# Layer norms that signal part by part, and a plain second-norm copy behind the scaled one

## What was changed

Three edits. The four instructions of a norm each signal, and each transpose waits for its own part. In the second norm (j = 2) the power for the scaled kind is taken first and alone, the one for the plain kind once the scaled copy is done; the plain copy into `z` becomes a step `z2` of its own between `route_a` and `route_b`. The four order strings are new, 621 steps become 623 (one more for each tile); their digits are left out here.

```diff
-    steps = [("res0", 0), ("ln_stats", 2)] + late + [("ln_apply", 2), ("T", 2), ("gate", 0), ("route_a", 0),
+    steps = [("res0", 0), ("ln_stats", 2)] + late + [("ln_apply", 2), ("T", 2), ("gate", 0), ("route_a", 0), ("z2", 0),
                                                      ("route_b", 0), ("route_c", 0)]
...
+        rstd2_ready = sems("rstd2_ready")
...
-                    pe.wait_ge(z_ready[t], j)
                     src = tz if j == 2 else z[t]
                     for s in range(SUBS):
+                        pe.wait_ge(z_ready[t], SUBS * (j - 1) + s + 1)
                         mm = pe.transpose(BANK[b][:, P * s:P * s + P], src[:, s, :], ident[:, :])
...
-            def layer_norm(dst, src, kind, t):
+            def layer_norm(dst, src, kind, t, part_done=None):
                 for s in range(SUBS):
                     ins = dve.tensor_scalar(dst[:, s, :], src[:, s, :], mv[t][:, s, 0:1], rs[t][:, kind, s:s + 1],
                                             ALU.subtract, ALU.mult)
+                    if part_done is not None:
+                        ins.then_inc(part_done, 1)
...
-                        dve.wait_ge(rstd_ready[t], j)
+                        dve.wait_ge(rstd2_ready[t], 1)
                         if t:
                             wait_full(dve, 4, "T", 2, 0)
-                        layer_norm(tz, src, 1, t).then_inc(z_ready[t], 1)
-                    dve.wait_ge(rstd_ready[t], j)
-                    if j == 3:
-                        dve.wait_ge(x1z_ready[t], 1)
-                    layer_norm(z[t], src, 0, t).then_inc(z2_ready[t] if j == 2 else z_ready[t], 1)
+                        layer_norm(tz, src, 1, t, z_ready[t])
+                    else:
+                        dve.wait_ge(rstd_ready[t], j)
+                        if j == 3:
+                            dve.wait_ge(x1z_ready[t], 1)
+                        layer_norm(z[t], src, 0, t, z_ready[t])
+                elif name == "z2":
+                    dve.wait_ge(rstd_ready[t], 2)
+                    layer_norm(z[t], x_at[t], 0, t).then_inc(z2_ready[t], 1)
...
-                    kinds = 2 if j == 2 else 1
-                    pool.tensor_tensor(rs[t][:, 0:kinds, :], vv[t][:, 0:kinds, :], minus_half[:, 0:kinds, :],
-                                       ALU.pow).then_inc(rstd_ready[t], 1)
+                    if j == 2:
+                        pool.tensor_tensor(rs[t][:, 1, :], vv[t][:, 1, :], minus_half[:, 1, :],
+                                           ALU.pow).then_inc(rstd2_ready[t], 1)
+                    else:
+                        pool.tensor_tensor(rs[t][:, 0, :], vv[t][:, 0, :], minus_half[:, 0, :],
+                                           ALU.pow).then_inc(rstd_ready[t], 1)
...
                 elif name == "ln_apply" and j == 2:
+                    pool.wait_ge(z_ready[t], 2 * SUBS)
+                    pool.tensor_tensor(rs[t][:, 0, :], vv[t][:, 0, :], minus_half[:, 0, :],
+                                       ALU.pow).then_inc(rstd_ready[t], 1)
+                elif name == "z2":
                     pool.wait_ge(z2_ready[t], 1)
```

More of the change, by code:

```diff
@@ L191 @@
            + [of(t, second_experts(t)) for t in range(TILES)] + [of(1, [("w21s", p) for p in range(SUBS)])])
[L194 to L200, removed]
@@ L203 @@
[L203 to L209, removed]
@@ L212 @@
[L212 to L218, removed]
@@ L221 @@
[L221 to L227, removed]
+MERGE = ("000000000000000100000001000000001100000000016000010011011110001021021221122012211211116122222612"
+         "111122222211122222222211222221122222021110222222221122222222212120022121221131330303333230300333"
+         "330330031033333303003000031033336333303310030303333333130333330333333303301333130001104414444144"
+         "141414030144444444444444444144044440441414444444444444444444444144444444441144444441144444441444"
+         "444444444411414144444141444444444444444444144444144444114444411444155454545515555515551545155555"
+         "555555555555555555555555555555555555555555555555555555555555555555555555555555555555555555455555"
+         "55555555555555555555555555545555555555555555555")
@@ new lines @@
+MERGE_VECTOR = ("000000000000000000000010000000010100001000011000000101110010100210212012121120221112211212221211"
+         "012122212222212122122211122211222222212121222222222222620111222211622102222211031033301103361333"
+         "303333303333430003333300300330330333033033033033333003333033330333330330310330313330141044410141"
+         "440440441441444444441444441444464444444444444444441444144444144444441444444441441444444444444444"
+         "414444144144144144454114144444444444414444444114444444414444144114415454451555155455555555555555"
+         "555555555515555555555555555555555555555555555555555555555555555555555555555555555555555554555555"
+         "50555555555555545555555555555555555555555555555")
@@ new lines @@
+MERGE_SCALAR = ("000000000000000000100000000000001000000000101011001010110001211100201011212122212112222121211222"
+         "221221121221212202221221212212222212122212122212221121222222201211210133023302120112330033333333"
+         "230300303000331333333003030303303033033303333333033303033303333333031300034414340341011313403414"
+         "464166444444041444444144444440444444444444144414444444444444114444414444644444444411444444444414"
+         "414444141414144444441444444444144414444444141414444444444144411151555545515515554554455555555455"
+         "555455545555555455555555555555555555554555555555555555555555455555555555555555555555555555555555"
+         "55555555555555555555555555555555555555555555555")
@@ new lines @@
+MERGE_GPSIMD = ("000000300000000000000001110010000010000000000010010110021201010120110010222222221211221111002221"
+         "221212121102111222121222222221212221222212121122222102122223222224112420141031323143133134233333"
+         "033233433323130333330300343330043301330330403030003340334334304303030334143440430343434431334030"
+         "440444116661414144344444414434434414414444444444414444444444444441431444010444444444444144464444"
+         "114144411444444040444444444440444414404455511015541454444444514114155545555555545554555555555555"
+         "555445555454555555455555555555555555555151555555555155555155555555554155555555555555551155555555"
+         "55555555555555555555555555555555555555455555555")
@@ L1334, in _ @@
                         pool.wait_ge(loaded["rows"], 16)
-                    pool.wait_ge(z_ready[t], j)
+                    pool.wait_ge(z_ready[t], SUBS * j)
                     pool.tensor_tensor(x_at[t][:, :, :], x_at[t][:, :, :], bo.unsqueeze(1).to_broadcast([P, SUBS, D]),
```

## The program it belongs to

```python
x = x + xattn0(layernorm(x), ctx)       # 8 heads of 64
x = x + ffn0(layernorm(x))              # scaled by rsqrt(mean(z*z)+eps)*scale, top 4 of 16 experts, SwiGLU
x = x + xattn1(layernorm(x), ctx, ctx)  # 16 heads of 8
x = x + ffn1(layernorm(x))              # top 2 of 8 experts, silu
```

## Where the time went without the edit

| | before |
|---|---|
| median of 3 runs | 279.16 us (279.05 to 280.54) |
| the profiled execution's own time | 278.94 us |
| its span, slowest core | 277.4 us (cores 275.1 to 277.4) |
| PE busy | 260.2 us (94%) |
| DVE busy | 211.3 us (76%) |
| ACT busy | 197.4 us (71%) |
| POOL busy | 149.3 us (54%) |
| chain that ended last | PE 69%, DVE 15%, issue 7%, ACT 6%, POOL 2% |

### One profiled run, no edit

One profiled execution on the slowest core, in us unless ns is written; L12 is line 12 of the kernel. 1 busy time (PEld: TensorE's weight loads), 2 busy tenths in 40 slices (PEclk: granted clock), 3 DMA queues, 4 the chain that ended last, 5 costly groups with the idle time before them and its releaser, 6 DMA issues.

```text
span 277.4 us, 6496 instructions; the slowest of 8 cores (275.1 to 277.4 us)
## 1 busy us (share of the span) xinstructions
PE 260.2 (94%) x1837; PEld 196.0 (71%) x1837; DVE 211.3 (76%) x555; ACT 197.4 (71%) x470; POOL 149.3 (54%) x123
## 2 busy tenths in 40 slices
PE   7999798999999998989999898999999899999994
PEld 3743474546788766677788676987787597888784
DVE  0627768787878798997989988958875876578895
ACT  2576859999766557577977558987977249886760
POOL 2125115596676625705265237376867408999850
PEclk9999999999999999979999999999999999999999
DMA  6999400000000000000000000021101001900001
GB/s 191 262 343 331 158 0 2 0 1 4 1 2 0 4 1 0 4 0 2 2 1 4 0 2 1 4 77 40 38 22 22 2 0 31 231 9 1 2 38 38
DMA packets 3985, 12.99 MB, mean 47 GB/s; under 512 B 464, under 2 KB 864, under 8 KB 3440
## 3 DMA queue, kind: packets, MB, share of 16 engines
q1 hardware_dynamic: 3952, 12.59, 15.5%
HBM read 12.03 MB, written 0.56 MB: 45 GB/s over the span
## 4 chain that ended last, share of the span: by engine, by line
PE 69%; DVE 15%; issue 7%; ACT 6%; POOL 2%; DVEq 1%; ACTq 0%; POOLq 0%
PE ps L589 9%; PE ps L593 7%; PE ps L590 7%; PE ps L743 7%; PE ps L861 5%; PE ps L846 4%; PE ps L849 4%; PE ps L847 4%; PE ps L646 3%; PE ps L786 3%; ACT ex L936 3%; PE ps L693 3%; DVE x_at L1242 2%; PE ps L797 2%; PE ps L598 2%
## 5 line engine op out<-in xcount | busy, mean ns | idle before, releaser
L1363 POOL TENSOR_TENSOR work<-work 128x512 f32<-128x512 f32 x32 | 40.9, 1283 | 37.8 <-ACT work L982 37.7
L998 ACT ACTIVATE work<-ps 128x512 f32<-128x512 f32 x64 | 38.2, 598 | 9.2 <-PE ps L593 7.7
L1242 DVE SCALAR_TENSOR_TENSOR x_at<-ps,r,x_at 128x128 f32<-128x128 f32 x128 | 35.9, 343 | 4.4 <-PE ps L743 3.5
L743 PEld LDWEIGHTS ps<-w,work 128*128 128x128 f32 x256 | 33.2, 195 | 7.2 <-issue 5.5
L743 PE MATMUL ps<-w,work 128*128 128x128 f32 x256 | 35.6, 284 | 0.9 <-POOL work L1363 0.9
L517 POOL TENSOR_TENSOR s_lo<-work,s_hi 128x512 fp32r<-128x512 f32 x16 | 20.7, 1296 | 17.4 <-ACT s_hi L1003 14.6
L1252 DVE SCALAR_TENSOR_TENSOR work<-work,ps 128x512 f32<-128x512 f32 x32 | 21.4, 683 | 8.7 <-ACT work L998 8.5
L979 ACT ACTIVATE work<-work 128x512 f32<-128x512 f32 x32 | 20.3, 634 | 10.8 <-DVE work L1229 10.7
L1003 ACT ACTIVATE s_hi<-work 128x512 fp32r<-128x512 f32 x33 | 21.0, 637 | 9.0 <-PE ps L849 4.4
L1229 DVE TENSOR_SCALAR work<-ps,packed 128x512 f32<-128x512 f32 x32 | 23.6, 741 | 3.5 <-PE ps L593 3.5
L1260 DVE SCALAR_TENSOR_TENSOR work<-work,ps 128x512 f32<-128x512 f32 x32 | 21.5, 681 | 6.0 <-ACT work L998 4.4
(11 more groups left out here) (210 smaller groups left out, 667.1 us busy)
## 6 DMA issues: line engine op xcount, KB each, us to landing
work<-w SPq DMA_DIRECT2D x1, 2048.0 KB, 16.0
w_sb<-w SPq DMA_DIRECT2D x1, 2048.0 KB, 24.3
kp<-r_rows SPq DMA_DIRECT2D x7, 256.0 KB, 6.6
Cw<-r_rows SPq DMA_DIRECT2D x5, 256.0 KB, 4.5
work<-w10T SPq DMA_DIRECT2D x1, 1024.0 KB, 10.4
w<-w20T SPq DMA_DIRECT2D x1, 1024.0 KB, 18.1
ex<-qk SPq DMA_DIRECT2D x1, 512.0 KB, 4.0
ctx_t<-ctxT SPq DMA_DIRECT2D x2, 256.0 KB, 7.8
```

Source lines behind the costliest of these rows:

```text
L743: mm = pe.matmul(BANK[b][:, P * s:P * s + P], s0[:, j % 3, P * s:P * s + P], w20[:, j, :], start=True, stop=True, skip_group_check=True)
L998: act.activation(s1t[:, j % 6, :] if t else th1[:, j % 2, :], BANK[b], ACT.Tanh, scale=0.5).then_inc(th1_ready[t], 1)
L1242: ins = dve.scalar_tensor_tensor(out=x_at[t][:, s, :], in0=BANK[yb][:, P * s:P * s + P], scalar=r0[t][:, s, j:j + 1], in1=x_at[t][:, s, :] ...
L1363: pool.tensor_tensor(s0[:, j % 3, :], s0[:, j % 3, :], g0[:, j % 3, :], ALU.mult).then_inc(s0_ready[t], 1)
```

## Timing with the edit

The kernel now needs 0.82% more time.

The changed kernel takes 281.66 us (median of 12 runs, 281.19 to 284.18); the kernel before, timed beside it, 280.35 us (12 runs). The ratio is 1.0082, 95% interval [1.0052, 1.0111]: slower by 0.8%. In a later session the same pair gave 1.0078 [1.0042, 1.0114].

The account below looks back on a forecast made before the run. It took the kernel to be near TensorE's own pace (PE busy 94%), with gains only where PE stands. Power 0.6 plus parts 0.8, plain copy zero, made 1.4 us: 279.16 to 277.8 us, 8 in 10 between 275.6 and 280.6.

Parts of the forecast that it names:

- The power: Second norm, tile 1: a power over one kind, 1.02 us not 1.65, starts tz earlier; counted 0.6 us.
- The parts: Second norm, tile 1: with a signal per part, three of four transposes run under the norm; counted 0.8 us.
- The plain copy in tile 0: Behind route_a it misses GpSimd's subtraction, freeing 2 us of VectorE; nothing on PE's path waited, so zero.
- The order tables: New step orders: no row prices them, so they only widen the range both ways.
- The other side: Tile 1: plain copy's 1.1 us and table-moved steps lengthen the first weighted sum's chain; 280.8 us; slower by over 0.5%: 0.21.

Follow-up runs that it names:

- most of the chain cleared: Changed kernel with tile 0's third norm, tile 1's expert 1 eviction and tile 1's plain copy moved out of tile 1's route chain; 281.72 us, ratio 1.0070.
- the kernel with the exponential early: The kernel with most of the chain cleared, plus tile 1's route exponential (route_b) moved ahead of expert 2 on ScalarE; ratio 1.0052 [1.0025, 1.0079].

## Afterwards

### Why the prediction was wrong

It said 277.8 us, faster, between 275.6 and 280.6; the kernel took 281.66 us, 0.8% slower than the kernel before beside it (280.35). Of the 3.9 us between, 1.2 are the base: the prediction started from 279.16 us, the median of three runs, and twelve gave 280.35. The other 2.7 us are the change, forecast as a gain of 1.4 and measured as a loss of 1.3.

**The main cause** is the new place of a few steps between 94 and 118 us, where tile 1's route, the steps that pick its experts, meets tile 0's third norm. From the statistics of tile 1's second norm to the maximum of tile 0's second scores, the median core took 23.95 us instead of 21.24. VectorE's chain from the gate's product to the first weighted sum of tile 1 grew from 4.40 to 9.36 us, because a norm of tile 0, a second expert eviction and the plain copy now stand in it and four GpSimd operations collide with it; and TensorE waited 1.0 and 1.75 us at products of tile 1 with tile 0's transposes queued behind them. Nine moves in that stretch alone put back the order of before for these steps and set tile 1's plain copy ahead of the chain, with all else of the change kept (signals by part, split powers, the tables elsewhere). The kernel then took 279.23 us, ratio 0.9969 [0.9946, 0.9993] instead of 1.0078, and the stretch 21.67 us.

On cores whose clock did not fall the moves show apart: 278.9 us as changed; 277.6 with most of the chain cleared on VectorE and GpSimd; 276.0 with the transposes ahead of the products on TensorE as well (and the exponential ahead on ScalarE, which alone changed nothing); 275.5 in the kernel before. In the kernel's own time the first of these gained nothing (281.72 us against 281.51): TensorE still stood 1.95 us at a product, and on some cores its clock fell right behind.

In tile 1 of the kernel before, the power of the second norm ended at 97.83 us, and VectorE was in the second of two weighted sums until 98.4 (start, us, engine, line, form, [idle before it]):

```profile
97.30 1.13 DVE L1242 SCALAR_TENSOR_TENSOR x_at<-ps,r,x_at 128x128 f32<-128x128 f32 x4 [0.17 <-DVE x_at L1242]
```

Point by point:

- *The power, 0.6 us.* It said that the scaled copy, tz, starts 0.63 us earlier because the power takes 1.02 us instead of 1.65. The power does, but in tile 1 tz was not waiting for it; it started at 98.34 us, behind that sum. With the norm's change alone under the old tables tz came no earlier, 4.1 us behind the statistics in both. The new tables move one of the sums behind tz, and only then does the power count: tz starts 3.76 us behind the statistics with the old norm and 3.13 with the new one, which is the forecast 0.63. Even that does not reach the gate's product: with the nine moves it comes 12.2 us behind the statistics, as in the kernel before, since VectorE has other steps queued ahead of it. The step took a row's duration for a wait, without looking at what the waiting engine did.
- *The parts, 0.8 us.* Right as a mechanism: TensorE's waits for tz and z are gone from its list. With the norm's change alone under the old tables tile 1's gate product came 0.4 us earlier (11.8 us behind the statistics instead of 12.2), which was lost in the chain behind it. In the changed kernel it comes 9.4 us behind them, but only because tile 0's third norm, an eviction and the plain copy now stand behind it; with these back ahead it is 12.2 again.
- *The plain copy in tile 0, zero.* The collision went as forecast: 3.17 us became 1.11, though another step met the same subtraction. That it counts for nothing is not shown: from tile 0's statistics to tile 1's the norm's change alone took 54.4 us (53.8 before), together with the new tables 53.2, and no run tells the copy's part in it.
- *The order tables, priced at zero.* This is the step that failed: "no row that prices them", and so counted at nothing but width. The full diff holds the new orders, and the trace of before holds which steps stand between `route_a` and the first sum; to weave both and read what comes in between would have shown the norm and the evictions in the chain. Alone, with the norm as it was, the tables made the kernel 3.3% slower, part of it by a lower clock. Tile 1's plain copy was left out of the sum as well, though named: with it between the route's steps the stretch above was 1.6 us longer than before under the old tables, and in the cleared order 1.9 us longer than with it ahead of them.
- *The other side, 280.8 us.* The mechanism named there is the one that ran: the plain copy in the route chain, and other steps moved in by the tables. It was given a chance of 0.21 and sized from the copy's 1.1 us alone. Missing were the collisions (1.72 us of the chain, shown by cutting four GpSimd operations short) and TensorE's own order with ScalarE's copies (1.7 us on cores with an undisturbed clock, 277.7 to 276.0).

What stays open. TensorE's order was put back only with the chain cleared already, so what it is worth alone isn't shown. The parts do not add: the stretch grew by 1.6 us with the norm's change alone, by 4.2 with the tables alone (one core), by 2.7 with both. The plain copy's own share is in these: in the cleared order part of its 1.9 us came from a norm that slid onto GpSimd's products. And behind the stretch, from the maximum of tile 0's second scores to the end, cores at full clock take 0.8 us longer than before (161.1 against 160.3), with the nine moves too; where that arises was not looked for.

### What to carry to other kernels

In a kernel of in-order queues a new order is a change of its own, and often the larger one: list, for each chain of small dependent steps, what now stands between its first and last step on each engine, before counting what a wait gives back. A wait is only worth its length if the waiting engine has nothing queued ahead; read the queue ahead of it, not the duration of what it waits for. When one chain has been shortened and the time stays, look at the order of the next engine. And compare one stretch between the same two steps on cores at the same clock: here it repeats to 0.2 us or better, while the kernel's time moves by 1 us and more with the core on which the clock falls.

### What the runs showed of the hardware

Small VectorE steps that read both their inputs from SBUF are held until a GpSimd operation that runs beside them ends. In the changed kernel a step on 64 values per partition takes 0.67 us instead of 0.22: from 110.71 to 111.38 us, beside a GpSimd addition from 110.03 to 111.30. In the kernel with the exponential early one took 1.00 us. With GpSimd's operations cut to a sixteenth all were back at 0.22 or 0.23. A step with one input in PSUM was not held: in the kernel before the gate's product took its 0.22 us at 106.47, beside a GpSimd product from 106.38 to 107.68. The Trainium skill, in "SBUF — State Buffer", section "SBUF: two separate sides", says that the port pair which VectorE and GpSimd share is an exclusive lock, held for the whole instruction, and that a VectorE step with two SBUF inputs or a GpSimd operation, whichever starts second, "fully blocks"; the ends of these pairs agree with it to a tenth of a microsecond.

Some cores lose the clock for a moment, and the slowest core is then one of them. Core 0 of the changed kernel, in stretches of 2 us (stretch, us, then busy us of PE, PEld, DVE, ACT and POOL, then the granted clock, DMA share and GB/s):

```profile
120.00:122.00 2.00, 0.84 (x9) 0.68 (x7) 2.00 (x5) 2.00 (x9) 0.38 (x1) 1.00 0.00 0
122.00:124.00 2.00, 2.00 (x7) 1.71 (x8) 1.90 (x5) 2.00 (x10) 0.00 (x0) 0.51 0.00 0
124.00:126.00 2.00, 2.00 (x14) 2.00 (x14) 2.00 (x7) 1.62 (x4) 0.22 (x1) 0.64 0.00 0
```

TensorE is busy 0.84 of 2 us, and then the clock is at its lower level, 1.2 GHz, for most of the next 4 us. Cores 1, 2, 3 and 7 of the same run keep 2.4 GHz there, and core 0 itself kept it from 108 to 114 us, though TensorE was busy for only 0.24 us between 108 and 110. What decides it these rows don't show.

In the kernel before the cores that lost it so stood at 277.2 us against 275.5 for those that did not, 1.7 us; in the changed kernel at 279.3 against 278.9. The difference lies behind tile 0's second scores: from there to the end cores whose clock fell at 120 to 126 us took 161.8 to 162.2 us in both kernels, the others 160.3 before and 161.1 after, so the fall hides the 0.8 us that the changed kernel loses there. The runs do not show why. It hides gains too: with most of the chain cleared the fall came at 108 to 112 us on two of eight cores and cost 1.6 us there (24.5 us for the stretch instead of 22.9), so that the 1.3 us won show on the cores at full clock and not in the kernel's time.
